# Stores moved from SyncE's queue to GpSimd's in a two-layer kernel over 64 channels

**Profiler page.** One profiled execution on the slowest core, in us unless ns is written; L12 is line 12 of the kernel. 1 busy time (PEld: TensorE's weight loads), 2 busy tenths in 40 slices (PEclk: granted clock), 3 DMA queues, 4 the chain that ended last, 5 costly groups with the idle time before them and its releaser, 6 DMA issues.

```text
span 1402.8 us, 25665 instructions
## 1 busy us (share of the span) xinstructions
PE 1398.2 (100%) x6151; PEld 1154.0 (82%) x6151; DVE 1221.6 (87%) x1415; ACT 1062.7 (76%) x1547; POOL 533.0 (38%) x999
## 2 busy tenths in 40 slices
PE   9999999999999999999999999999999999999998
PEld 6888888888888888888888888888888888888887
DVE  8988888898888988888888888898888988888885
ACT  7777777777777777777777777777777777777777
POOL 3642433424334244343442433424334244343430
PEclk9999999999999999999999999999999999999999
DMA  9999999999999999999999999999999999999996
GB/s 381 419 423 423 423 423 423 413 412 407 416 405 403 414 407 414 407 407 411 408 413 411 405 412 408 409 414 403 415 408 406 418 404 415 410 402 419 403 410 273
DMA packets 121835, 571.43 MB, mean 407 GB/s; under 512 B 13664, under 2 KB 13920, under 8 KB 89440
## 3 DMA queue, kind: packets, MB, share of 16 engines
q1 hardware_dynamic: 121824, 571.30, 100.6%
HBM read 302.81 MB, written 268.44 MB: 407 GB/s over the span
## 4 chain that ended last, share of the span: by engine, by line
PE 99%; ACT 0%; DMA 0%; issue 0%; ACTq 0%
PE h_psum L381 16%; PE h_psum L382 16%; PE h_psum L383 16%; PE y_psum L442 16%; PE y_psum L443 16%; PE y_psum L444 16%; ACT y_out L497 0%; PE h_psum L390 0%; DMA lead_head<-lead_first 0%; PE h_psum L408 0%; PE y_psum L420 0%; PE h_psum L409 0%; PE h_psum L401 0%; PE y_psum L424 0%; PE y_psum L428 0%
## 5 line engine op out<-in xcount | busy, mean ns | idle before, releaser
L497 ACT ACTIVATE y_out<-y_psum,norm_now 128x512 f32<-128x512 f32 x1024 | 712.6, 788 | 0.0
L309 DVE TENSOR_TENSOR x_lo<-x_raw,x_hi 128x1024 fp32r<-128x1024 f32 x508 | 622.6, 1226 | 17.5
L474 ACT ACTIVATE h_hi<-h_psum,norm_now 128x512 fp32r<-128x512 f32 x254 | 198.2, 780 | 329.7 <-PE h_psum L383 325.6
L443 PE MATMUL y_psum<-h_lo,w_hi 128*128 128x512 f32 x1020 | 396.7, 389 | 0.0
L444 PE MATMUL y_psum<-h_hi,w_lo 128*128 128x512 f32 x1020 | 396.7, 389 | 0.0
L442 PE MATMUL y_psum<-h_hi,w_hi 128*128 128x512 f32 x1020 | 396.7, 389 | 0.0
L381 PE MATMUL h_psum<-x_hi,w_hi 128*128 128x512 f32 x1016 | 395.2, 389 | 0.0
L382 PE MATMUL h_psum<-x_lo,w_hi 128*128 128x512 f32 x1016 | 395.2, 389 | 0.0
L383 PE MATMUL h_psum<-x_hi,w_lo 128*128 128x512 f32 x1016 | 395.2, 389 | 0.0
L314 DVE CAST x_hi<-x_raw 128x1024 fp32r<-128x1024 f32 x506 | 347.6, 687 | 2.0 <-DMA x_raw<-x 2.0
L230 POOL TENSOR_TENSOR norm_now<-par_now,rinv 128x5 f32<-128x5 f32 x62 | 36.2, 585 | 731.5 <-ACT y_out L497 731.4
(11 more groups left out here) (63 smaller groups left out, 396.0 us busy)
## 6 DMA issues: line engine op xcount, KB each, us to landing
out<-y_out SPq DMA_DIRECT2D x508, 512.0 KB, 8.6
x_raw<-x SPq DMA_DIRECT2D x253, 1024.0 KB, 11.2
w_raw<-weights SPq DMA_DIRECT2D x63, 512.0 KB, 11.1
lead_raw<-lead SPq DMA_DIRECT2D x8, 256.0 KB, 4.8
out<-y_out SPq DMA_DIRECT2D x7, 256.0 KB, 2.1
x_raw<-lead_x SPq DMA_DIRECT2D x2, 512.0 KB, 6.5
par<-params SPq DMA_DIRECT2D x1, 775.0 KB, 14.7
lead_head<-lead_first SPq DMA_DIRECT2D x1, 512.0 KB, 3.7
```

Of the source, the lines that this page charges most:

```text
L309: dve.tensor_tensor(x_lo[:, slot, cols], x_raw[:, slot, cols], x_hi[:, slot, cols].bitcast(F32), ALU.subtract).then_inc(x_split, 1)
L443: pe.matmul(acc, wh, hl[:, cols], start=False, stop=False)
L474: act.activation(to[:, slot, :], h_psum[:, slot, :], ACT_FN.Relu, **norm(0, w_slot)).then_inc(h_done, parts)
L497: act.activation(y_out[:, slot, chunk(j)][:, cols], y_bank(j, n)[:, cols], ACT_FN.Sigmoid, **norm(1 + j, w_slot)).then_inc(y_done, 1)
```

**Starting point.**

| | before |
|---|---|
| time, median of 3 runs | 1404.85 us |
| time of the profiled execution | 1404.58 us |
| span of the profiled execution | 1402.8 us |
| PE busy, matmuls | 1398.2 us (100%), 6151 |
| VectorE (DVE) busy | 1221.6 us (87%) |
| ScalarE (ACT) busy | 1062.7 us (76%) |
| GpSimd (POOL) busy | 533.0 us (38%) |
| chain of waits, by engine | PE 99% |
| granted TensorE clock, whole span | 1.00 |
| DMA | 571.43 MB, mean 407 GB/s, all on one hardware queue |
| SyncE's queue waits ahead of stores (L184) for ScalarE | 808.1 us, 507 times |
| SyncE's queue waits ahead of x loads (L153) for VectorE | 28.4 us, 67 times |
| VectorE's cast of x (L314) waits for its load | 2.0 us, 3 times |
| GpSimd waits at L230 for ScalarE | 731.4 us, 61 times |

**Task.**

```python
h = jnp.einsum('bdc,cid->bci', x, W1) + b1[None]        # d = 512, i = 128
h = (h - m1[None]) * (g1[None] * jax.lax.rsqrt(v1 + EPS)[None]) + be1[None]
h = jax.nn.relu(h)
y = jnp.einsum('bci,cdi->bcd', h, W2) + b2[None]
y = (y - m2[None]) * (g2[None] * jax.lax.rsqrt(v2 + EPS)[None]) + be2[None]
w = jax.nn.sigmoid(jnp.transpose(y, (0, 2, 1)))
```

**Modification.** SyncE keeps all loads, and the stores of the last body (the last eight units) on semaphores of their own. The stores of the other 248 units are issued by GpSimd. Its norm operations of one channel, before in one run, are cut in four parts, one behind the stores of each unit; the old wait for `y_done` ahead of the write to norm_now falls away, since the waits of the stores cover it. ScalarE's wait for a free y_out slot names the semaphore of whichever queue stored it.

```diff
--- before.py
+++ after.py
@@ -36,7 +36,7 @@
     GROUPS = 1 + J
     HC = J * NB // HALVES
     LW = FW // HALVES
-    assert inter == P and J == 4 and U_BODY % X_SLOTS == 0 and U_BODY % H_SLOTS == 0
+    assert Q == 4 and inter == P and J == 4 and U_BODY % X_SLOTS == 0 and U_BODY % H_SLOTS == 0
     assert CH_PER_BODY == W_SLOTS and BODIES >= 3 and Q >= 4
 
     with ExitStack() as ctx:
@@ -83,6 +83,7 @@
         x_loaded = [sem(f"x_loaded{s}") for s in range(X_SLOTS)]
         w_loaded = [sem(f"w_loaded{s}") for s in range(W_SLOTS)]
         out_stored = [sem(f"out_stored{s}") for s in range(X_SLOTS)]
+        last_stored = [sem(f"last_stored{s}") for s in range(X_SLOTS)]
         par_rest = sem("par_rest")
         dve_step = sem("dve_step")
         veps_set = sem("veps_set")
@@ -177,12 +178,12 @@
                             half = cols.start // HC
                             to = slice(cols.start - half * HC, cols.stop - half * HC)
                             sp.dma_start(out[unit, half, :, to], y_out[:, slot, cols])\
-                                .then_inc(out_stored[slot], DMA)
-                    else:
+                                .then_inc(last_stored[slot], DMA)
+                    elif last:
                         for n in range(HALVES):
                             sp.wait_ge(y_done, J * unit + (n + 1) * J // HALVES)
                             sp.dma_start(out[unit, n, :, :], y_out[:, slot, half_cols(n)])\
-                                .then_inc(out_stored[slot], DMA)
+                                .then_inc(last_stored[slot], DMA)
 
             sp.dma_start(lead_head[:, :], lead_first[:, :]).then_inc(head_loaded, DMA)
             sp.dma_start(par[:, 0:W_SLOTS, :, :], params[:, 0:W_SLOTS, :, :]).then_inc(par_first, DMA)
@@ -198,14 +199,16 @@
             bodies(sp, body)
 
             for s in range(X_SLOTS):
-                stores = HALVES * UNITS // X_SLOTS + (J - HALVES if s >= X_SLOTS - 2 else 0) + (1 if s == X_SLOTS - 1 else 0)
-                sp.wait_ge(out_stored[s], DMA * stores)
+                stores = HALVES * U_BODY // X_SLOTS + (J - HALVES if s >= X_SLOTS - 2 else 0) + (1 if s == X_SLOTS - 1 else 0)
+                sp.wait_ge(last_stored[s], DMA * stores)
+                sp.wait_ge(out_stored[s], DMA * HALVES * (UNITS - U_BODY) // X_SLOTS)
 
         @block.gpsimd
         def _(pool):
-            def set_norm(kinds, slots, before, number, free):
-
-                done = [before]
+            def norm_part(part, slot, channel, kinds):
+
+                slots = slice(slot, slot + 1)
+                done = [NORM_STEPS * (channel - W_SLOTS) + (0, 4, 8, 12)[part]]
 
                 def step(instruction):
 
@@ -217,38 +220,41 @@
                 scale, bias = (norm_now[:, slots, n, :] for n in range(2))
                 v, r, f = veps[:, slots, :], rinv[:, slots, :], fix[:, slots, :]
                 eps, minus_half, three_halves = (consts[:, n, slots, :] for n in range(3))
-                step(pool.tensor_tensor(v, var, eps, ALU.add))
-                step(pool.tensor_tensor(r, v, minus_half, ALU.pow))
-                step(pool.tensor_tensor(v, v, minus_half, ALU.mult))
-                for _ in range(2):
+                if part == 0:
+                    step(pool.tensor_copy(kinds, par[:, bass.ds(channel, 1), :, :]))
+                    step(pool.tensor_tensor(v, var, eps, ALU.add))
+                    step(pool.tensor_tensor(r, v, minus_half, ALU.pow))
+                    step(pool.tensor_tensor(v, v, minus_half, ALU.mult))
+                elif part < 3:
 
                     step(pool.tensor_tensor(f, r, r, ALU.mult))
                     step(pool.tensor_tensor(f, f, v, ALU.mult))
                     step(pool.tensor_tensor(f, f, three_halves, ALU.add))
                     step(pool.tensor_tensor(r, r, f, ALU.mult))
-                pool.wait_ge(y_done, free)
-                step(pool.tensor_tensor(scale, gamma, r, ALU.mult))
-                step(pool.tensor_tensor(f, b, mean, ALU.subtract))
-                pool.tensor_tensor(f, f, scale, ALU.mult).then_inc(norm_mid, 1)
-                pool.wait_ge(norm_mid, number)
-                pool.tensor_tensor(bias, f, beta, ALU.add).then_inc(norms_set, 1)
+                else:
+                    step(pool.tensor_tensor(scale, gamma, r, ALU.mult))
+                    step(pool.tensor_tensor(f, b, mean, ALU.subtract))
+                    pool.tensor_tensor(f, f, scale, ALU.mult).then_inc(norm_mid, 1)
+                    pool.wait_ge(norm_mid, channel - W_SLOTS + 1)
+                    pool.tensor_tensor(bias, f, beta, ALU.add).then_inc(norms_set, 1)
 
             def body(g, first=False, last=False):
                 if last:
                     return
-                for slot in range(W_SLOTS):
-                    channel = CH_PER_BODY * g + W_SLOTS + slot
-                    at = NORM_STEPS * (channel - W_SLOTS)
-                    kinds = par_now[:, slot:slot + 1, :, :]
-                    pool.tensor_copy(kinds, par[:, bass.ds(channel, 1), :, :]).then_inc(norm_step, 1)
-                    pool.wait_ge(norm_step, at + 1)
-                    set_norm(kinds, slice(slot, slot + 1), at + 1,
-                             channel - W_SLOTS + 1, J * Q * (channel - W_SLOTS + 1))
+                for k in range(U_BODY):
+                    unit, out_slot = U_BODY * g + k, k % X_SLOTS
+                    for n in range(HALVES):
+                        pool.wait_ge(y_done, J * unit + (n + 1) * J // HALVES)
+                        pool.dma_start(out[unit, n, :, :], y_out[:, out_slot, half_cols(n)])\
+                            .then_inc(out_stored[out_slot], DMA)
+                    if first and k == 0:
+                        pool.wait_ge(par_rest, DMA)
+                    slot = k // Q
+                    norm_part(k % Q, slot, CH_PER_BODY * g + W_SLOTS + slot, par_now[:, slot:slot + 1, :, :])
 
             for n, value in enumerate((EPS, -0.5, 1.5)):
                 pool.memset(consts[:, n, :, :], value).then_inc(consts_set, 1)
             pool.wait_ge(consts_set, 3)
-            pool.wait_ge(par_rest, DMA)
             bodies(pool, body)
 
         @block.vector
@@ -488,7 +494,7 @@
             def finish_y(unit, k, stored, final):
                 slot, w_slot = k % X_SLOTS, k // Q % W_SLOTS
                 if stored is not None:
-                    act.wait_ge(out_stored[slot], stored)
+                    act.wait_ge(*stored)
                 for j in range(J):
                     parts = 2 if final and j == J - 1 else 1
                     for n in range(parts):
@@ -500,7 +506,11 @@
             def body(g, first=False, last=False):
                 for k in range(U_BODY):
                     n = k + 1
-                    stored = None if first and k < X_SLOTS else DMA * HALVES * (U_BODY // X_SLOTS * g + k // X_SLOTS)
+                    stored = (out_stored[k % X_SLOTS], DMA * HALVES * (U_BODY // X_SLOTS * g + k // X_SLOTS))
+                    if first and k < X_SLOTS:
+                        stored = None
+                    if last and k >= X_SLOTS:
+                        stored = (last_stored[k % X_SLOTS], DMA * HALVES)
                     if not (last and n == U_BODY):
                         unit = U_BODY * g + n
                         finish_h(unit, n, CH_PER_BODY * g + n // Q,
```

**After the run.** Change in run time: +0.14%.

The changed kernel took 1406.26 us in the median of 20 runs (1405.24 to 1414.89), the kernel before in runs on the same chips 1404.82 us (1404.52 to 1406.32). The medians differ by 1.4 us, 0.10%. Over all runs the ratio is 1.0014, with a 95% interval of 1.0007 to 1.0020; it lies above that of the medians, as three of the 20 runs took 1408.6, 1412.8 and 1414.9 us, while of the 20 of before none took over 1406.32. The kernel is slower, by less than 0.2%.

The account below looks back on a forecast made before the run. The prediction took TensorE, at 227 ns per matmul, to bound the kernel where the change acts. Its sum was 1404.85 - 0 (gain) + 0 (added cost), forecast as 1405 us, range 1403 to 1450.

Parts of the forecast that it names:

- TensorE bounds the kernel, and nothing is to be gained: Whole span: 6151 matmuls at 227 ns make 1396 of 1402.8 us, so the removed SyncE waits gain nil.
- What it adds has slack: 8.5 us are free for GpSimd to be late.: At y_out slots: a store lands 7.8 us after issue, its slot is wanted after 16.3 us, leaving 8.5 us free.
- The sum's "+ 0": Last term of 1404.85 - 0 + 0: what the change adds was claimed to cost nothing.
- VectorE's margin of 0.65 us a unit: VectorE has 0.65 us free per unit; held up by 1 us, it would cost 90 us, taken to be rarer.
- The strongest way to a slower kernel, 5% of the DMA engines' rate lost: Stores on another queue, interleaved with loads, cut the DMA rate to 401 GB/s: about 1430 us; no chance of its own.
- the 0.2% that was thought likeliest: Whole kernel's time within 0.2% of before, chance 0.50; slower by over 0.2% had 0.46, faster 0.04.
- The upper end: Top of the range predicted for the whole kernel's time, 1450 us.

**Why the prediction was right, and where its sum was off.**

**The main cause of the measured outcome.** The changed kernel is 1.4 us slower because ScalarE, between 40 and 75 us, waited 8.2 us for stores to free the y_out slot it had to write, and TensorE behind it lost 1.43 us; later it lost nothing. Two things made the stores late, and they add up. First, GpSimd issued them 5 to 9 us behind SyncE in the first units, since it waits 6.1 us for parameters and has norm operations between stores. Second, they had left the queue of the loads. While both queues have work waiting, the DMA engines serve them packet for packet (431 packets of each from 40 to 50 us), and an x load's packet is 8 KB, a store's 4 KB. That left the stores 157 GB/s where they need 193, and one store took 18.7 us to land; before, in one queue, the same store took 15.0. For that store the late issue was 4.4 us, the longer landing 3.7, and 4.0 us were free.

Either one taken away shrinks the loss. With the packets made equal by loads in rows of 4 KB, and GpSimd as late as before, ScalarE waited for no store, and nothing was lost up to 104 us. With the first eight units stored by SyncE, so that in the first 56 us no store was late and none had a queue of its own, an execution of 1405.09 us lost nothing, though from 100 to 200 us stores landed in 16.5 us in the median and ScalarE waited 24.1 us for stores in all. With the first stores issued earlier, though still on GpSimd's queue, the loss fell to 0.68 us; with them issued 3.4 to 5.6 us later it rose to 2.02. The norm operations dealt out alone, with the stores on SyncE, cost nothing (1404.70 us against 1404.83).

**TensorE bounds the kernel, and nothing is to be gained.** Right. Its matmuls still start 227 ns apart, and the head and the last eight units did not change. SyncE's waits ahead of stores were gone, x loads landed 3.2 us sooner in the steady stretch, and nobody was waiting for them.

**"What it adds has slack: 8.5 us are free for GpSimd to be late."** This is the term that was mis-sized. It took the landing time of the steady stretch before, 7.8 us, for the whole kernel, and put the need for the slot 16.3 us after the issue of its last store, where the trace has 19.0. At the start the DMA engines have arrears (more is asked of them than they have moved), and the store that later made the stall landed in 15.0 us even before the change: 4.0 us were free, not 8.5. The change used 8.1, by late issue and by slower landing. The sum's "+ 0" was + 1.43 us. The trace of before held the number; a window on the start would have shown it.

**VectorE's margin of 0.65 us a unit.** Not touched: its cast of x took 687 ns before and after, its busy time went from 1221.6 to 1222.2 us.

**The strongest way to a slower kernel, 5% of the DMA engines' rate lost.** The place was right and the quantity wrong. The total did not fall (from 94 to 138 us 422 GB/s before and 424 after, from 1000 to 1044 us 409 and 414). What changed is how it is shared. When the packets were made equal by storing 8 KB rows, the stores moved 212 GB/s and ScalarE waited for none, but x loads landed in 17.6 us, VectorE waited 6.5 us for them, and 1.0 us was lost all the same. The waiting bytes are the same: in one queue both kinds met their time at the start (stores 13.4 us in the median, x loads 15.6), and with two queues, as long as a load's rows were of 8 KB, one of them missed it. The Trainium skill, page "DMA: Bandwidth & Descriptors", section "Issuing engines are not separate DMA queues", says that DMAs of all issuing engines interleave on the same 16 DMA engines and that several issuers save only issue time; the total rates here agree.

**The time and the range.** 1405 us was predicted, 1406.26 measured, inside 1403 to 1450 and within the 0.2% that was thought likeliest. In the steady stretch the zero held for the reason given. At the start it did not, and that the miss came to 1.4 us and not to more was not worked out by anything in the prediction: to that extent the number was luck. The upper end was too far out, as the longest execution of any kernel here took 1418.6 us. But single executions do run longer than the median: with the stores of the first 48 units put back on SyncE's queue, the median was 1411.35 us, and a traced execution of 1412.08 us had ScalarE waiting 172.1 us for stores. The changed kernel's own three long runs (1408.6 to 1414.9 us) are likely the same, but none of them was traced, so that is argued and not shown.

**What stays open.** Why some executions of one kernel run long and others do not. In the kernels with the first 48 or the first 8 units stored by SyncE executions over 1408 us were 9 of 14 and 5 of 12, and ScalarE's loop was cut in two there besides; whether that made them more frequent was not tested. Long ones were 3 of 20 of the changed kernel, but none (1407.4 us at most) of 33 of the three kernels that stored on GpSimd's queue from the first unit on with the first stores earlier, with them later, or in rows of 8 KB; of the 11 of the one with loads in rows of 4 KB, one took 1412.5 us. The loads held back on SyncE to where the one queue had held them, with the stores left to GpSimd, were not measured; the loads near the stall were issued within 0.7 us of those of before, so earlier loads are an unlikely cause. Each account of the start rests on one traced execution per kernel. In the long execution the first half of a unit landed near 9 us after issue and the second, issued 1.3 us later, near 18; this was not explained.

**What to carry to other kernels.**

In this kernel, with the DMA engines near their rate, moving the stores to a queue of their own did not add room; it set how loads and stores shared what there was, in proportion to their packet sizes while both waited, and took away the order in which one queue had served both. Before splitting, read the time to landing of each kind in the worst window, not the median one, and hold it against what its buffer slots allow; then ask whether both kinds keep slack at a share set by packets. And look at what the engine that is to issue the stores waits for in the first units, where one wait for a late load (6.1 us here) shifted all stores behind it.

**What the runs showed of the hardware that was not expected.**

- Two queues with work waiting were served packet for packet: in the changed kernel 431 and 431 packets from 40 to 50 us at load rows of 8 KB and store rows of 4 KB; 297 and 291 from 50 to 60 us when stores had 8 KB rows too; 574 and 573 there when loads had 4 KB rows.
- Loads in rows of 4 KB in place of 8 KB lowered the early rate only from 423 to 419 GB/s, and yet the kernel before took 6.85 us more (1411.61 against 1404.76). VectorE waited 104.7 us for x, 81.4 of them after 680 us, where most of the time was lost; why so late is not shown.
- Under the same 4 KB rows the kernel with two queues was the faster one, 1407.06 against 1411.61 us. These were two runs beside the same kernel before, and why was not looked into.
- GpSimd's operations on 5 elements mostly took 0.20, 0.52 or 1.19 us, and the same operation took longer when it stood elsewhere in time: its norm step `fix * veps` averaged 695 ns before and 856 ns with the norm parts dealt out alone. VectorE's own operations did not get longer (687 and 686 ns for its cast of x). That VectorE's work beside them makes the difference is likely, but no run here separates it.
